# An LSTM with a residual on one core: VectorE's loop in nested four-step turns, and an interleaved row order

## The chip, the cores and the metric

One core of a Trainium2 chip runs the whole program. The metric is the device time of one execution in microseconds (us); lower is better. TensorE does the matrix products (PE), VectorE the elementwise work (DVE), ScalarE the tanh and the copies (ACT), and SyncE issues the transfers (SP). PEld is TensorE's weight load.

## What is computed

An LSTM over 512 steps, batch 8, input and state width 512, whose hidden states are added to its input:

```python
xW = jnp.einsum('ntd,dg->ntg', x, Wx) + b          # x: (8, 512, 512), Wx: (512, 2048)
def step(carry, xw_t):
    prev_h, prev_c = carry
    a = xw_t + prev_h @ Wh                          # Wh: (512, 2048), prev_h: (8, 512)
    i, f, o = sigmoid(a[:, :Hd]), sigmoid(a[:, Hd:2*Hd]), sigmoid(a[:, 2*Hd:3*Hd])
    g = jnp.tanh(a[:, 3*Hd:])
    next_c = f * prev_c + i * g
    next_h = o * jnp.tanh(next_c)
    return (next_h, next_c), next_h
out = x + hs
```

Each step needs the state of the step before, so 512 short rounds over several engines follow one another.

## The kernel before

**Numbers.** Each fp32 operand is split into two fp16 parts (`wh_hi` and `wh_lo`, and the two parts of h in `h_win`), scaled by powers of two that the setup finds from the largest entries (`most_parts`, `power_of`, `scale_of`).

**Blocks, turns, chunks.** A block is 16 steps (32 blocks), a turn is 4 steps (4 turns in a block). In each turn TensorE also makes one chunk of the input projection (a quarter of a block, `p_proj`). VectorE scales it and adds the bias into `staged` (`evacuate`, L629), and SyncE moves it with four DMAs of 128 KB (`place_seeds`, L274) into `seeds`, a ring from which ScalarE copies each step's starting sums into the PSUM banks `rec[0]` and `rec[1]` (`seed`). A DMA of `place_seeds` writes 8 rows (partitions) that lie next to each other, 16 KB into each, in pieces of 1 KB. Chunks are made six turns ahead (`FIRST = 6`): six in the setup, the rest in the loop.

**A step.** The hidden state is cut into two halves (`cut` 0 and 1). TensorE adds the recurrent products on top of the seeds (`recur`, L350, 128 matmuls a step). VectorE then turns the sums by a 32x32 transpose (`turn_gates`, L755), adds the two fp16 parts' rows (`sum_gates`, L762), ScalarE takes the tanh of all gates (L526), VectorE forms the products and the new cell (L770, L778), ScalarE the tanh of the cell (L532), and VectorE the new h twice, as fp16 and as fp32, and their difference (L792, L793, L799). TensorE's next step waits for `s_h[0]` (the difference of half 0), and later for `s_h[1]`. Semaphores such as `s_turned` and `s_gates` count both halves, so VectorE holds two turn numbers in registers.

**Extra work of VectorE in a block.** After a step's own twelve instructions come, by the step's place: a piece of the low part of x (L609), the residual add (`add_x`, L635), at step 10 the largest entry of a whole x block (L654, `most_now`), at step 14 the scale from it, and at the end of each turn the chunk's evacuation (L629).

**Loops.** VectorE's and ScalarE's loop bodies hold a whole block, 16 steps written out. There are seven such loops in a row (`BLOCK_SEGMENTS`), for blocks 0, 1 to 11, 12 to 27, 28, 29, 30 and 31; the second and the third differ in one wait (325 and 326 instructions of VectorE). TensorE's loop body holds one turn, in four loops (`TURN_SEGMENTS`) that change at turns 4, 116 and 122.

**Setup.** SyncE loads Wx, h0, four x blocks, Wh, b and twelve more x blocks. VectorE finds the largest entries, the scales are spread over the partitions by TensorE (`broadcast_powers`, L367 and L369, once for Wx, h0 and once for Wh), and the projections of the first chunks, their seeds and the product of h0 (L350 into `p_set`, bank `p`) follow. VectorE's L749 adds that product to the seeds of step 0, which opens the recurrence.

Of the kernel before, what the change touches and what calls it, by code (L numbers as in the profile page):

```python
# [27 lines left out]
def lstm_residual_kernel(nc, x, h0, wx, wh, b, out):  # L28
    fp32, fp16, i32 = mybir.dt.float32, mybir.dt.float16, mybir.dt.int32
    ALU = mybir.AluOpType  # L30
    ACT = mybir.ActivationFunctionType
    AX = mybir.AxisListType
# [23 lines left out]
    FIRST = QUADS + 2  # L56
# [3 lines left out]
    LANDED = 16 * Q * 2  # L60
    GC = Q * N
    WINDOW = 5 * N
# [19 lines left out]
    with ctx:  # L82
# [27 lines left out]
        staged = [sb(f"staged{j}", [P, COLS], fp32) for j in range(QUADS)]  # L110
# [4 lines left out]
        h_now = [sb(f"h_now{i}", [P, K, N], fp32) for i in range(2)]  # L115
# [19 lines left out]
        x_scale = sb("x_scale", [P, SCALED], fp32)  # L135
        x_unit = sb("x_unit", [P, 2], fp32)
        unit_now = sb("unit_now", [P, 1], fp32)
        most_now = sb("most_now", [P, 1], fp32)
        power_new = sb("power_new", [P, 1], fp32)
        power_held = sb("power_held", [P, 1], fp32)  # L140
# [23 lines left out]
        def window(win, k, q):  # L164

            at = (Q - 1 - q) * N
            return win[:, k, at:at + ROWS]

        def parts_of(win, slices, part):
            at = (1 + 2 * part) * N  # L170
            return win[:, slices, at:at + N]

        def seeds_at(step):
# [26 lines left out]
        s_x_most = sem("x_most")  # L200
        s_x_clamped = sem("x_clamped")
        s_x_power = sem("x_power")
        s_x_held = sem("x_power_held")
# [9 lines left out]
        s_seed_in = [sem(f"seed_rows_landed{j}") for j in range(QUADS)]  # L213
        s_bank_set = sem("bank_bits_set")
        s_seeded = sem("seeded")
        s_turned = sem("products_turned")
        s_rec = [sem(f"rec{v}") for v in range(C)]
        s_h = [sem(f"h{v}") for v in range(C)]
        s_summed = sem("summed_ready")
        s_gates = sem("gates_ready")  # L220
        s_products = sem("products_ready")
        s_cell = sem("cell_ready")
        s_tanh_c = sem("tanh_c_ready")
        s_h_made = sem("h_made")
# [7 lines left out]
        PROJ, HALF_PROJ, XT, NEXT, LATE, OUT = 1, 2, 4, 8, 16, 32  # L232
        late = XRING - SCALED
        last_next, last_xt = BLOCKS - SCALED, BLOCKS - AHEAD
        BLOCK_SEGMENTS = [(0, 1, PROJ | XT | NEXT), (1, late, PROJ | XT | NEXT | OUT), (late, last_next, PROJ | XT | NEXT | LATE | OUT),
                          (last_next, last_xt, PROJ | XT | OUT), (last_xt, BLOCKS - 2, PROJ | OUT),
                          (BLOCKS - 2, BLOCKS - 1, HALF_PROJ | OUT), (BLOCKS - 1, BLOCKS, OUT)]
# [3 lines left out]
        def projects(parts, group):  # L241
            return parts & PROJ or (parts & HALF_PROJ and group < 2)

        def chunk_block(blk, group):

            return blk + (FIRST + group) // QUADS

# [4 lines left out]
        def _(sp):  # L252
# [15 lines left out]
            def place_seeds(chunk, j, slot):  # L268
# [13 lines left out]

            for chunk in range(FIRST + QUADS):
                place_seeds(chunk, chunk % QUADS, chunk // QUADS * ST)
            for first, end in ((1, XRING + 1), (XRING + 1, BLOCKS - 2)):
                with sp.Fori(first, end) as blk:
                    slots = [sp.snap(((blk + i) % RING_BLOCKS) * ST) for i in (1, 2)]
                    for group in range(GROUPS):
                        if group == GROUPS - 1:
                            store(blk - 1)  # L290
                            if end == XRING + 1:

                                sp.wait_ge(s_x_in, 16 * blk)
                                sp.dma_start(x_rows[:, ds((blk - 1) % XRING, 1), :].rearrange("p s d -> p (s d)"),
                                             x[:, ds((blk - 1 + XRING) * ST, ST), :]).then_inc(s_x_in, 16)
                        place_seeds(blk * GROUPS + (FIRST + group), (FIRST + group) % QUADS, slots[chunk_block(0, group) - 1])
            for group in range(2):
                place_seeds((BLOCKS - 2) * GROUPS + FIRST + group, (FIRST + group) % QUADS, (BLOCKS - 1) % RING_BLOCKS * ST)
# [7 lines left out]
        def _(pool):  # L306
# [5 lines left out]
            nc.gpsimd.memset(x_scaled[:, :], 0.0).then_inc(s_x_in, 16)  # L312
# [5 lines left out]
        def _(pe):  # L318
# [53 lines left out]
            for blk in range(AHEAD):  # L372
                pe.wait_ge(s_x_scaled, (blk + 1) * PIECES)
                transpose_x(XT_BANKS[blk], staged[blk])

            broadcast_powers(2)
# [7 lines left out]
            for k in range(K):  # L384

                pe.wait_ge(s_wx_split, k + 1)
# [13 lines left out]
            pe.wait_ge(s_seeded, 1)  # L400
# [12 lines left out]
            for first, end, parts in TURN_SEGMENTS:  # L413
                with pe.Fori(first, end) as turn:
# [5 lines left out]
                    for u in range(UNROLL):  # L420
# [3 lines left out]
                        pe.wait_ge(s_seeded, pe.snap(steps * C - 1))  # L424
# [3 lines left out]
                        pe.wait_ge(s_seeded, pe.snap(steps * C))  # L428
# [37 lines left out]
        def _(act):  # L466
# [15 lines left out]
            def seed(cut, step):  # L482
                nc.scalar.activation(rec[cut][:, 0:HALF], seeds_at(step)[:, cut * HALF:(cut + 1) * HALF],  # L483
                                     ACT.Copy).then_inc(s_seeded, 1)
# [6 lines left out]
            for blk in range(AHEAD):  # L491
                scale_x(staged[blk][:, :], blk * D, x_scale[:, blk:blk + 1], PIECES)
# [30 lines left out]
            def tanh_gates(cut, turn):  # L523

                act.wait_ge(s_summed, turn)
                nc.scalar.activation(gates[cut][:, 0:GATES * GC], summed[cut][:, :], ACT.Tanh,  # L526
                                     scale=unit_reg).then_inc(s_gates, 1)

            def tanh_cell(cut, turn):

                act.wait_ge(s_cell, turn)
                nc.scalar.activation(tanh_c[cut][:, :], gates[cut][:, GATES * GC:(GATES + 1) * GC], ACT.Tanh,  # L532
                                     scale=0.5).then_inc(s_tanh_c, 1)

            def keep_h(step, u):
# [5 lines left out]
                                     h_win[u % 2][:, :, N:].rearrange("p k (s z) -> p k s z", s=2)[:, :, :, 0:N],  # L541
# [8 lines left out]
            for first, end, parts in BLOCK_SEGMENTS:  # L550
                with act.Fori(first, end) as blk:
# [4 lines left out]
                    for group, u in itertools.product(range(GROUPS), range(UNROLL)):  # L556
                        at = group * UNROLL + u
                        step = step0 + at
                        turns = [step * C + cut + 1 for cut in range(C)]
                        if at == ST - 1 and not end == BLOCKS:  # L560

                            for j in range(QUADS):
                                act.wait_ge(s_seed_in[j], (blk + 2) * LANDED)
                        tanh_gates(0, turns[0])
                        seed(0, step + 1)
                        tanh_gates(1, turns[1])
# [335 lines left out]
```

## Time and profile before

| | |
|---|---|
| median of 3 runs | 2073.05 us (2070.63 to 2073.16) |
| the profiled execution's own time | 2061.55 us |
| its span, first to last instruction | 2059.7 us |
| TensorE busy | 1451.7 us, 70% |
| VectorE busy | 1388.7 us, 67% |
| ScalarE busy | 943.7 us, 46% |
| the chain that ended last | PE 48%, DVE 31%, issue 10%, ACT 7%, DMA 2% |
| start of the recurrence (L749) | 98.46 us into the span |

No engine is full. The chain of waits is the view to start from: it goes back from the last instruction to whatever released it, so its shares add up to the span. "Issue" in it is time in which an engine waited for nothing that the profile shows.

### The profile page before, as it was taken

Reading aid. Unit: us, or ns where it says so; the run is one execution under the profiler, and the core shown is the slowest. Engines: PE = TensorE matmul, PEld = TensorE weight load, DVE = VectorE, ACT = ScalarE, POOL = GpSimd, SP = SyncE. Lnnn points to the kernel's source line nnn. Section 1 sums busy time; section 2 is a strip of 40 time slices with the busy share of each in tenths; the row PEclk is TensorE's granted clock in tenths of the full one; section 3 lists DMA queues with packets and bytes.
Section 4 is the critical chain, followed back from the end, with each engine's and each line's share of the span. In section 5 each row is a group of like instructions: output and inputs, shape, how many; then the busy total and the mean of one; then the engine's idle time right before and its main releaser. Section 6 shows DMA issues by size and latency. Waiting matters only on the chain.

```text
span 2059.7 us, 157758 instructions
## 1 busy us (share of the span) xinstructions
PE 1451.7 (70%) x67598; PEld 1108.6 (54%) x67598; DVE 1388.7 (67%) x7779; ACT 943.7 (46%) x3846; POOL 1.2 (0%) x9
## 2 busy tenths in 40 slices
PE   1467777777777777777777777777777777777754
PEld 1245555555555555555555555555555555555554
DVE  7257777777777777766666766667666667676665
ACT  2234444445444445444444444444444444444443
POOL 0000000000000000000000000000000000000000
PEclk8699999999999999999999999999999999999999
DMA  7422323332333333323332222332232232232310
GB/s 264 51 34 35 49 43 48 44 41 41 47 45 47 45 47 46 45 33 46 44 44 44 37 38 37 41 41 36 37 41 36 37 46 36 34 43 37 42 21 11
DMA packets 79767, 94.48 MB, mean 46 GB/s; under 512 B 4760, under 2 KB 70296, under 8 KB 78496
## 3 DMA queue, kind: packets, MB, share of 16 engines
q1 hardware_dynamic: 79648, 93.36, 30.7%
q14 instruction: 101, 0.83, 0.2%
q8 instruction: 18, 0.29, 0.1%
HBM read 17.84 MB, written 8.39 MB: 13 GB/s over the span
## 4 chain that ended last, share of the span: by engine, by line
PE 48%; DVE 31%; issue 10%; ACT 7%; DMA 2%; SPq 1%; DVEq 1%; ACTq 0%
PE rec L350 47%; DVE turned L755 8%; ACT gates L526 7%; DVE summed L762 6%; DVE products L770 6%; DVE h_win L799 3%; DVE h_win L792 2%; DVE h_now L793 2%; DVE gates L778 2%; DMA seeds<-staged 1%; DMA x_rows<-in_x_dram 1%; SPq L274 1%; PE p_proj L337 0%; DVE most_parts L654 0%; DVEq L806 0%
## 5 line engine op out<-in xcount | busy, mean ns | idle before, releaser
L350 PE MATMUL rec<-wh_parts,h_win 128*32 128x128 f16 x65536 | 1024.2, 221 | 551.7 <-DVE h_win L799 510.7
L350 PEld LDWEIGHTS rec<-wh_parts,h_win 128*32 128x32 f16 x65536 | 948.1, 98 | 728.9 <-ACT rec L483 710.9
L755 DVE STREAM_TRANSPOSE turned<-rec 128x128 f32<-128x128 f32 x1024 | 324.8, 317 | 339.1 <-PE rec L350 248.1
L526 ACT ACTIVATE gates<-summed 128x64 f32<-128x64 f32 x1024 | 262.4, 256 | 584.9 <-DVE summed L762 584.9
L540 ACT ACTIVATE b_raw_then_rows<-h_win 128x64 f16 (+1 forms) x512 | 249.1, 487 | 317.6 <-DVE h_win L799 317.6
L770 DVE SCALAR_TENSOR_TENSOR products<-gates 128x48 f32<-128x48 f32 x1024 | 207.9, 203 | 123.7 <-ACT gates L526 120.9
L483 ACT ACTIVATE rec<-seeds 128x128 f32 (+1 forms) x1026 | 269.7, 263 | 37.1 <-DVE seeds L749 37.1
L532 ACT ACTIVATE tanh_c<-gates 128x16 f32<-128x16 f32 x1024 | 212.0, 207 | 131.8 <-DVE gates L778 131.8
L762 DVE TENSOR_TENSOR summed<-turned 128x64 f32<-128x64 f32 x1024 | 228.2, 223 | 23.3 <-issue 3.9
L792 DVE TENSOR_TENSOR h_win<-products,tanh_c 128x16 f16<-128x16 f32 x1024 | 176.0, 172 | 80.9 <-ACT tanh_c L532 80.9
L337 PE MATMUL p_proj<-wx_hi,xt_hi 128*128 (+1 forms) x496 | 194.9, 393 | 0.0
L799 DVE TENSOR_TENSOR h_win<-h_now,h_win 128x16 f16<-128x16 f32 x1024 | 179.1, 175 | 17.5
L337 PE MATMUL p_proj<-wx_lo,xt_hi 128*128 (+1 forms) x496 | 190.0, 383 | 0.0
L337 PE MATMUL p_proj<-wx_hi,xt_lo 128*128 (+1 forms) x496 | 190.0, 383 | 0.0
L778 DVE SCALAR_TENSOR_TENSOR gates<-products 128x16 f32<-128x16 f32 x1024 | 172.4, 168 | 0.0
L793 DVE TENSOR_TENSOR h_now<-products,tanh_c 128x16 f32<-128x16 f32 x1024 | 172.3, 168 | 0.0
L629 DVE SCALAR_TENSOR_TENSOR staged<-p_proj,unit_now,bias_rows 128x512 f32<-128x512 f32 x122 | 91.6, 751 | 6.6
L337 PEld LDWEIGHTS p_proj<-wx_hi,xt_lo 128*128 (+1 forms) x496 | 48.9, 99 | 59.9 <-issue 2.5
L337 PEld LDWEIGHTS p_proj<-wx_hi,xt_hi 128*128 (+1 forms) x496 | 47.5, 96 | 52.8 <-issue 1.8
L337 PEld LDWEIGHTS p_proj<-wx_lo,xt_hi 128*128 (+1 forms) x496 | 49.0, 99 | 0.9
L635 DVE SCALAR_TENSOR_TENSOR b_raw_then_rows<-p_out,x_rows 128x128 f32 (+1 forms) x125 | 36.9, 295 | 15.0 <-PE p_out L331 1.3
L473 ACT ACTIVATE x_scaled<-x_rows,scale_new 128x128 f32 (+1 forms) x115 | 46.1, 401 | 0.2
(113 smaller groups left out, 339.4 us busy)
## 6 DMA issues: line engine op xcount, KB each, us to landing
seeds<-staged SPq DMA_DIRECT2D x512, 128.0 KB
x_rows<-in_x_dram SPq DMA_DIRECT2D x32, 256.0 KB
out_dram<-b_raw_then_rows SPq DMA_DIRECT2D x32, 256.0 KB
seeds<-in_L_cond_Wx_dram SPq DMA_DIRECT2D x4, 1024.0 KB, 7.9
seeds<-in_L_cond_Wh_dram SPq DMA_DIRECT2D x4, 1024.0 KB, 19.7
b_raw_then_rows<-in_L_cond_b_dram SPq DMA_DIRECT2D x1, 1024.0 KB, 24.0
h_rows<-in_cond_dram SPq DMA_DIRECT2D x1, 16.0 KB
```

What stands on the lines that cost most here:

```text
L337: m = nc.tensor.matmul(bank[:, :].rearrange("p (s g f) -> p s g f", s=K, g=GATES), xt[:, k, ds(x_at, P)], quad_columns(w, k, w_at), start= ...
L350: m = nc.tensor.matmul(to[j * ROWS:(j + 1) * ROWS, :].rearrange("p (g f) -> p g f", g=GATES), window(win, k, q), by_gate(w)[:, k, :, q * C ...
L483: nc.scalar.activation(rec[cut][:, 0:HALF], seeds_at(step)[:, cut * HALF:(cut + 1) * HALF], ACT.Copy).then_inc(s_seeded, 1)
L526: nc.scalar.activation(gates[cut][:, 0:GATES * GC], summed[cut][:, :], ACT.Tanh, scale=unit_reg).then_inc(s_gates, 1)
L540: nc.scalar.activation(h_hist[:, ds(at * K, K), :, :, ds(step % ST, 1)].rearrange("p k s b t -> p k s (b t)"), h_win[u % 2][:, :, N:].rear ...
L755: nc.vector.transpose(turned[u % 2][:, cut * GATES:(cut + 1) * GATES, :], rec[cut][:, 0:HALF].rearrange("p (g f) -> p g f", g=GATES)).then ...
L762: nc.vector.tensor_tensor(summed[cut][:, :].rearrange("p (g r) -> p g r", g=GATES), both[:, :, 0:GC], both[:, :, GC:2 * GC], ALU.add).then ...
L770: nc.vector.scalar_tensor_tensor(products[cut][:, :], gate[:, 0:3 * c], 1.0, gate[:, 3 * c:6 * c], ALU.add, ALU.mult).then_inc(s_products, 1)
L778: nc.vector.scalar_tensor_tensor(gates[cut][:, 4 * c:5 * c], products[cut][:, c:2 * c], 0.5, products[cut][:, 0:c], ALU.mult, ALU.add).the ...
L792: nc.vector.tensor_tensor(high, o3, tanh3, ALU.mult)
L793: nc.vector.tensor_tensor(whole, o3, tanh3, ALU.mult).then_inc(s_h_made, 1)
L799: nc.vector.tensor_tensor(low, whole, high, ALU.subtract).then_inc(s_h[cut], 1)
```

## The change

- **VectorE's loop.** Each block loop now holds an inner loop of three turns (four steps written out) and the fourth turn behind it. A block's body is 170 instructions of VectorE in place of 325, and has six loops in place of seven (`LATE` is gone). Addresses of `staged`, the output and x are worked out from registers in each turn.
- **Rows batch first.** In each strip of 32 rows the row is now `4 * batch + 2 * q + part`, where it was `8 * (2 * part + q) + batch`. So `sum_gates` adds rows 0, 2, 4.. to rows 1, 3, 5.. of `turned`; the two fp16 parts of h lie next to each other in `h_win`, each batch four elements on; `new_h` and `split_h` write `h_win` with the half's two slices innermost; and each DMA of `place_seeds` writes 8 rows that are 4 apart. Sizes and pieces stay.
- **Semaphores per half.** `s_seeded`, `s_turned`, `s_summed`, `s_gates`, `s_products`, `s_cell`, `s_tanh_c` and `s_h_made` are one for each half; each waits for the step's number.
- **Seeds.** `FIRST` is 5: chunk 4 is evacuated after L749's add, and the others one turn later. One semaphore counts the seeds of chunks 4 and up, so the evacuation of a chunk now waits until the chunk before it has landed (before: the chunk four before).
- **x scale in pieces.** A quarter of x's largest entry in each turn (128 columns), a small reduce over the four, then as before. `power_new` and `power_held` are gone.
- **Setup.** VectorE takes h0's largest entry after Wx's. TensorE's second `broadcast_powers` stands after the first half of the projections. The first evacuation also waits for all x loads.

```diff
-    FIRST = QUADS + 2
+    FIRST = QUADS + 1
-    WINDOW = 5 * N
+    WINDOW = ROWS + 2
...
-            at = (Q - 1 - q) * N
+            at = 2 * (Q - 1 - q)
             return win[:, k, at:at + ROWS]
...
-                        row = j * ROWS + (part * Q + q) * N
-                        sp.dma_start(seeds[row:row + N, ds(slot, ST), :], staged[j][:, q * C * HALF:(q + 1) * C * HALF]
-                                     ).then_inc(s_seed_in[j], 16)
+                        row = j * ROWS + Q * q + part
+                        sp.dma_start(seeds[row:(j + 1) * ROWS:SPREAD, ds(slot, ST), :],
+                                     staged[:, j * COLS + q * C * HALF:j * COLS + (q + 1) * C * HALF]).then_inc(done, 16)
...
-            broadcast_powers(2)
...
+                if k == 2:
+                    broadcast_powers(2)
...
-                                        both[:, :, 0:GC], both[:, :, GC:2 * GC], ALU.add).then_inc(s_summed, 1)
+                                        both[:, :, 0:ROWS:2], both[:, :, 1:ROWS:2], ALU.add).then_inc(s_summed[cut], 1)
...
-                nc.vector.tensor_tensor(high, o3, tanh3, ALU.mult)
-                nc.vector.tensor_tensor(whole, o3, tanh3, ALU.mult).then_inc(s_h_made, 1)
+                nc.vector.tensor_tensor(high, o_gate.rearrange("p (b s) -> p b s", s=Q),
+                                        tanh_c[cut][:, :].rearrange("p (b s) -> p b s", s=Q), ALU.mult)
+                nc.vector.tensor_tensor(h_now[u % 2][:, cut, :], o_gate, tanh_c[cut][:, :], ALU.mult).then_inc(s_h_made[cut], 1)
...
+            dve.wait_ge(s_x_rest, X_LOADED)
             dve.wait_ge(s_bias_rows, 1)
...
+            dve.wait_ge(s_unit, 1)
+            evacuate(QUADS, 0, 0, PROJ_BANKS[0], unit_now[:, 0:1])
...
+                one_step(dve.snap(step0 + 4), 3)
+                if parts & PROJ or parts & LAST_PROJ and not last:
+
+                    dve.wait_ge(s_seed_in, landed(turn + (FIRST - 1)))
...
             for first, end, parts in BLOCK_SEGMENTS:
                 with dve.Fori(first, end) as blk:
...
+                    with dve.Fori(0, GROUPS - 1) as group:
+                        four_steps(blk, group, parts, False)
+                    four_steps(blk, GROUPS - 1, parts, True)
```

VectorE at the end of a block and the head of the next, before (ISA is a group of register operations):

```order
L799 TENSOR_TENSOR h_win<-h_now,h_win 128x2x8
L625 REGISTER_ALU
L629 SCALAR_TENSOR_TENSOR staged<-p_proj,unit_now,bias_rows 128x512
L806 REGISTER_ALU
L806 COMPARE_AND_BRANCH
```
```order
L806 ISA
L812 ISA
L754 ISA
L755 STREAM_TRANSPOSE turned<-rec 128x128
L760 ISA
L762 TENSOR_TENSOR summed<-turned 128x64
```

The branch goes back over 16 steps to the three register groups, once in a block. After the change the same place of the third inner turn and the head of the fourth reads:

```order
L791 TENSOR_TENSOR h_win<-h_now,h_win 128x8x2
L859 ISA
L627 REGISTER_ALU
L628 ISA
L628 SCALAR_TENSOR_TENSOR staged<-p_proj,unit_now,bias_rows 128x512
L869 REGISTER_ALU
L869 COMPARE_AND_BRANCH
L751 ISA
L752 STREAM_TRANSPOSE turned<-rec 128x128
L759 TENSOR_TENSOR summed<-turned 128x64
L752 STREAM_TRANSPOSE turned<-rec 128x128
```

There is a branch behind every turn, more register work ahead of the evacuation, and none left between the first transpose and its sum.

TensorE in the setup, before, from x's last transposes to the first projections:

```order
L321 MATMUL rec<-ident,staged 128x128 x4
L367 MATMUL p_scale<-ident,most 4x128
L369 MATMUL p_scale<-top_diag,ones 128x4
L381 MATMUL rec<-ident 128x128 x2
L337 MATMUL p_proj<-wx_hi,xt_hi 128x512
```

And after (L370 and L372 are L367 and L369 of before; 24 rows of the projections' first half stand ahead of them, of which the last three are shown):

```order
L340 MATMUL p_spare<-wx_hi,xt_hi 128x512
L340 MATMUL p_spare<-wx_lo,xt_hi 128x512
L340 MATMUL p_spare<-wx_hi,xt_lo 128x512
L370 MATMUL p_scale<-ident,most 4x128
L372 MATMUL p_scale<-top_diag,ones 128x4
L340 MATMUL p_proj<-wx_hi,xt_hi 128x512
```

Half of the projections no longer stands behind Wh's largest entry.

## Rows read from the trace of the kernel before

**Rows 1.** The cores' view: span, mean granted TensorE clock.

```profile
core 0: 2059.7 us, clock 0.976
```

**Rows 2.** The chain around one step: start us, us, what (x is instructions).

```profile
1018.08 2.00 PE rec L350 x128
...
1020.10 0.33 DVE turned L755
...
1020.45 0.23 DVE summed L762
...
1021.73 1.99 PE rec L350 x128
```

**Rows 3.** The timeline of VectorE: first transposes of blocks 2, 12 and 27.

```profile
233.16 0.32 DVE L755 STREAM_TRANSPOSE turned<-rec 128x128 f32<-128x128 f32 x1 [0.38 <-PE rec L350]
...
819.22 0.32 DVE L755 STREAM_TRANSPOSE turned<-rec 128x128 f32<-128x128 f32 x1 [0.23 <-PE rec L350]
...
1754.84 0.32 DVE L755 STREAM_TRANSPOSE turned<-rec 128x128 f32<-128x128 f32 x1 [2.96 <-issue]
```

**Rows 4.** DMA queues from 300 to 700 us, then from 900 to 1300 us.

```profile
DMA packets 16619, 17.85 MB, mean 45 GB/s; under 512 B 983, under 2 KB 14828, under 8 KB 16619
...
q1 hardware_dynamic: 16619, 17.85, 32.2%
...
q14 instruction: 31, 0.25, 0.3%
```

**Rows 5.** Waits of the whole run: who waited for what, us, times, longest.

```profile
DVE turned L755 <- issue: 44.5, 15, 3.2
...
PE rec L350 <- issue: 15.5, 4, 8.8
```

**Rows 6.** The chain from setup to step 3 (L504 and L350 into p: timelines).

```profile
47.53 0.58 PE p_scale L369 x2
...
52.47 0.65 PE p_spare L337 x3
...
52.88 0.71 ACT L504 ACTIVATE bias_rows<-b_raw_then_rows,bias_unit 128x512 f32<-128x512 f32 x1
...
59.05 1.42 DVE staged L629 x2
60.58 0.66 SPq L274
...
71.40 3.61 PE L350 MATMUL p<-wh_parts,h_win 128*32 128x128 f16 x128 [5.33 <-DVE wh_parts L740]
...
76.48 21.86 DMA seeds<-staged
...
98.46 0.49 DVE seeds L749
...
106.80 8.85 issue
...
125.26 1.62 issue
```

**Rows 7.** DMA rate in 40 slices of the stretch 59.8 to 71.4 us.

```profile
GB/s 0 0 0 0 35 74 145 230 57 53 56 46 56 92 60 57 46 53 49 53 60 92 60 49 46 53 53 49 71 88 53 50 49 56 49 53 78 81 53 42
```

**Rows 8.** The chain at the end of a block, VectorE's branch.

```profile
408.05 0.06 DVEq L806
408.10 0.25 issue
```

**Rows 9.** The page's groups: count, then busy us, mean ns, idle before.

```profile
L526 ACT ACTIVATE gates<-summed 128x64 f32<-128x64 f32 x1024 | 262.4, 256 | 584.9 <-DVE summed L762 584.9
L540 ACT ACTIVATE b_raw_then_rows<-h_win 128x64 f16 (+1 forms) x512 | 249.1, 487 | 317.6 <-DVE h_win L799 317.6
...
L762 DVE TENSOR_TENSOR summed<-turned 128x64 f32<-128x64 f32 x1024 | 228.2, 223 | 23.3 <-issue 3.9
...
L793 DVE TENSOR_TENSOR h_now<-products,tanh_c 128x16 f32<-128x16 f32 x1024 | 172.3, 168 | 0.0
```

More of the change, by code:

```diff
@@ L109, in lstm_residual_kernel @@
         out_rows = shared[:, 2 * D:4 * D].rearrange("p (s d) -> p s d", s=2)
-        staged = [sb(f"staged{j}", [P, COLS], fp32) for j in range(QUADS)]
+        staged = sb("staged", [P, QUADS * COLS], fp32)
         bias_rows = sb("bias_rows", [P, GATES * H], fp32)
@@ L113, in lstm_residual_kernel @@
         xt_lo = sb("xt_lo", [P, K, XT_RING * P], fp16)
-        h_now = [sb(f"h_now{i}", [P, K, N], fp32) for i in range(2)]
+        h_now = [sb(f"h_now{i}", [P, C, Q * N], fp32) for i in range(2)]
         h_win = [sb(f"h_win{i}", [P, K, WINDOW], fp16) for i in range(2)]
@@ L266, in _, with place_seeds @@
                 load_x(blk, s_x_rest)
-            def place_seeds(chunk, j, slot):
+            def place_seeds(chunk, j, slot, done):
                 sp.wait_ge(s_evac, chunk + 1)
@@ L281, in store @@
                              out_rows[:, ds(blk % 2, 1), :].rearrange("p s d -> p (s d)")).then_inc(s_stored, 16)
-            for chunk in range(FIRST + QUADS):
-                place_seeds(chunk, chunk % QUADS, chunk // QUADS * ST)
+            for chunk in range(QUADS):
+                place_seeds(chunk, chunk, 0, s_seed_first)
+            for chunk in range(QUADS, FIRST + QUADS):
+                place_seeds(chunk, chunk % QUADS, chunk // QUADS * ST, s_seed_in)
             for first, end in ((1, XRING + 1), (XRING + 1, BLOCKS - 2)):
@@ L685, in _ @@
             chain(i)
+            dve.wait_ge(s_small_t, 1)
+            most_of(most[:, H0:H0 + 1], p_set[:, 0:K * N], AX.X)
             w_whole(WX)
@@ L774, in new_cell @@
                 c = GC
[L776 removed]
+                dve.wait_ge(s_products[cut], turn)
                 nc.vector.scalar_tensor_tensor(gates[cut][:, 4 * c:5 * c], products[cut][:, c:2 * c], 0.5,
[L779 to L784 removed]
@@ new lines, in split_h, with one_step @@
+            def split_h(cut, turn, u):
+                high, low = [batch_first(parts_of(h_win[u % 2], slice(cut, K, C), part)) for part in range(2)]
+                dve.wait_ge(s_h_made[cut], turn)
+                nc.vector.tensor_tensor(low, h_now[u % 2][:, cut, :].rearrange("p (b s) -> p b s", s=Q), high,
+                                        ALU.subtract).then_inc(s_h[cut], 1)
+            def one_step(turn, u):
+                turn_gates(0, turn, u)
+                sum_gates(0, turn, u)
+                turn_gates(1, turn, u)
+                cell_products(0, turn)
+                sum_gates(1, turn, u)
+                new_cell(0, turn)
+                cell_products(1, turn)
+                new_h(0, turn, u)
+                new_cell(1, turn)
+                split_h(0, turn, u)
+                new_h(1, turn, u)
+                split_h(1, turn, u)
```

244 lines of the change are left out of this document (104 added, 140 removed).

## The prediction

> **What bounds the kernel now.** The cores' view gives a span of 2059.7 us at a mean clock of 0.976 [rows 1]; the profiled execution took 2061.55 us, the median of the runs is 2073.05 us. I read the chain first. One step is a ring: TensorE's 128 matmuls take 2.00 us, then transpose, sum, tanh, products, h, and TensorE starts again 3.65 us later (1021.73 - 1018.08) [rows 2]. 512 steps of 3.65 us are 1869 us. The other 191 us are the setup (98.46 us to the add that opens the recurrence [rows 6]) and whatever comes between steps. So three things can move the time: the ring, the gaps between steps, and the setup.
>
> The timeline of VectorE dates the blocks. Blocks 2 to 11 take (819.22 - 233.16) / 10 = 58.61 us each, which is 16 steps of 3.65 and 0.2 us. Blocks 12 to 26 take (1754.84 - 819.22) / 15 = 62.37 us each, though their work is the same [rows 3]. The waits name the place: the first transpose of a block waits for "issue" 15 times, 44.5 us in all, 3.2 us at most [rows 5]. The DMA view gives the reason. From 300 to 700 us every packet is one of q1 (16619 of 16619); from 900 to 1300 us there are 31 packets of instructions [rows 4]. So the body of 16 steps stays on the engine in the loop of blocks 1 to 11, and in the next loop, one instruction longer and placed elsewhere, part of it is loaded again in every block while VectorE stands.
>
> **VectorE's loop.** The body of a block shrinks from 326 to 170 instructions and all of blocks 1 to 27 runs in one loop. A body that stayed at 325 should stay at 170 wherever it begins. That takes away the whole excess of blocks 12 to 26: 15 x (62.37 - 58.61) = **-56.4 us**. It is more than the 44.5 us of waiting, since slow steps follow the stalls. Bounds: 0 if half the code is still reloaded, -60 with block 27.
>
> What the new loops cost: a taken branch is 0.06 us and 0.25 us of issue [rows 8], and register work follows. All of it runs on the sequencer while the evacuation is under way, and before it costs 0.2 us a block (58.61 against 16 x 3.65). An inner turn's head has 5 register operations where the block's head had 16, so I take the three inner turns as hidden. The outer turn has one branch more, but less register work; I take 0.1 us more. 31 x 0.1 = **+3 us**; bounds 0 and, if each of the three other turns costs 0.2 us too, +19 us. The quarter reduces, the dynamic addresses of add_x and the scale's chain stand in the time in which TensorE runs its 2.00 us and VectorE has nothing to do; without that cover each would cost some 0.1 us a block. The semaphores per half take register operations out between transpose and sum, where the gap is 0.02 us already (1020.45 - 1020.10 - 0.33) [rows 2]: nothing.
>
> **The row order in the ring.** The row order touches three instructions on the ring, by stepping single elements: the sum reads 64 fp32 elements as every other word, the fp16 product and the difference write 16 elements that each hop. No instruction of VectorE before does that. From below the cost is 0. From above the nearest row is ScalarE's L540, which scatters 64 fp16 elements: 487 ns against 256 ns for 64 packed ones in L526, 3.6 ns an element [rows 9]. On VectorE a packed element costs (223 - 168) / 48 = 1.15 ns [rows 9]. For the two h instructions, whose elements hop far, I take twice the packed price, an extra 16 x 1.15 = 18 ns each, 37 ns a step, x 512 = **+19 us** (0 to 59 us). For the sum I take nothing: its two inputs together read the same words as before, in order. That is a choice, and a rival below. TensorE's weight loads still read 32 packed columns, from another offset: 0.
>
> **The seeds' transfers.** In a burst the queue moves 145 to 230 GB/s, then it falls to about 57 [rows 7]. A chunk is 0.52 MB, so 9.2 us, and four of them one after another hold up the start: L749 waits for the DMA chain of 21.86 us [rows 6]. Packets of one DMA all go to 8 neighbouring rows. The burst shows that the engines can move four times as much as the destination drains. With rows 4 apart the destination is spread, and I take SyncE's issue as the limit, 0.69 us a DMA with its gap [rows 6].
> The Trainium skill (SBUF - State Buffer, "Door 1: The DMA port swizzle") says that four neighbouring partitions share one port of about 27 GB/s, so 8 neighbours reach two ports and 8 rows at a step of 4 reach eight; the measured 57 GB/s is two ports' worth. By it a chunk's data would take 2.4 us.
>
> **Setup.** The bias rows are ready at 52.88 + 0.71 = 53.6 us. Before, projections end just ahead of 59.05 us, the first evacuation [rows 6]. After, half of them are done while VectorE still searches Wh, and the other half, 8 groups of 0.65 us, follows the power's broadcast (47.53 + 0.58): 53.3 us. So the evacuation starts at 53.6 us, 5.4 us earlier. The product of h0 starts 12.35 us after the evacuation as before (71.40 - 59.05) and takes 3.61 us: it is done at 69.6 us. Seeds: 54.3 us, 16 DMAs x 0.69 us, some 2 us to land: 67.4 us. That is under the product, which is late next. L749 at 69.7 us in place of 98.46: **-28.7 us**. Bounds: if the transfers keep 57 GB/s, only -5.4 us; if TensorE is late with its second broadcast at the low clock, some 2 us less. The new wait for x's loads: the queue is empty at 59.8 us [rows 7], and I take it as empty at 53.6 us too; if not, up to 6 us of this gain go. Taking h0's entry after Wx's leaves the same work ahead of the scales: 0.
>
> **TensorE's own code.** TensorE waits for "issue" four times, 15.5 us [rows 5]: 8.85 us right after the start and 1.62 us two steps on [rows 6]. The long one lies under the seeds of chunk 5, the short ones under no transfer. I take it that loads of instructions queue behind the choked seeds. With those gone the two long ones (8.85 and about 4.2) shrink to the short one's 1.6: **-9.8 us** (0 to -12).
>
> **FIRST = 5 and the new wait.** ScalarE needs the next block's seeds three steps and a half after the evacuation, some 11.6 us, and every chunk must have landed when the next is evacuated, 14.6 us later; behind ScalarE's wait stand the tanh and with them the ring. At 57 GB/s landing takes about 11 us after the evacuation, so the cover is 0.6 us thin; at the spread rate it is ample. Cost 0. If the cover were gone, each 1 us would cost 31 us.
>
> **The sum.** -56.4 + 3 + 19 - 28.7 - 9.8 = -72.9 us; 2059.7 becomes 1986.8 us, the execution 1988.6 us. The median lay 11.5 us above the profiled execution. If the instruction stalls are worse there, that part goes too; if not, it stays. I take a third of it: **1992 us**.
>
> **Rivals.**
> *A, the sum pays too.* Reading every other word at half rate costs 64 x 1.15 = 74 ns a step, in the ring: x 512 = +38 us, 2030 us. For: it is a real change of each port's pattern. Against: no row. Chance 0.2.
> The Trainium skill (Vector Engine (DVE) Microarchitecture Reference, "Measured stream behaviour on trn2") says that a port keeps its rate only for runs of two adjacent words, and lists 1.75 to 2.5 ns a column for single words that hop against 1.05; as an estimate from those figures, 64 elements would cost 45 to 93 ns, +23 to +48 us. No run here shows it yet.
> *B, the transfers stay slow.* The limit is not the neighbouring rows but the eight pieces of a DMA. Then the setup saves 5.4 us and TensorE's waits stay: +33 us, 2025 us. For: the rate is flat over all of [rows 7] after the burst. Against: the burst itself. Chance 0.12.
> *C, the reloads stay.* The branches every four steps keep loading instructions: the 56.4 us do not go, 2048 us. Against it: ten blocks with a branch each and not one instruction packet [rows 3, 4]. Chance 0.05.
> *D, slower.* VectorE's stepped elements cost what ScalarE's do, 3.6 ns: (64 + 16 + 16) x 3.6 = 346 ns a step in place of 37, x 512 = +158 us: 2150 us. It decides from 0.19 us a step on, where the 92 us saved elsewhere are eaten up. For: the only row with scattered elements says so. Against: that is another engine, and elements 32 bytes apart. Chance 0.09.
>
> **The numbers.** Forecast 0.54 with its own range 1968 to 2012 us (h free; the turns at 0.2 us); A 0.2, B 0.12, C 0.05, D 0.09. The range of 1968 to 2034 us takes in A and B and leaves out most of C, D and A with B. A change within 0.2% could not be told from none. All but D, and A with B, are faster: faster 0.89, same 0.02, slower 0.09.
>
> **What would show it.** No packets of instructions between 300 and 1700 us, and blocks 2 to 26 equal to within 0.1 us: the loop. The period of a step at 3.69 us: the row order; 3.76 is A, about 4 is D. L762's mean at 223 ns or 297 ns tells the forecast from A directly. L749 near 70 us, and the burst's rate held over a chunk: the ports; near 93 us is B. TensorE's "issue" under 6 us: its code. A block longer than 16 periods by more than 0.4 us: the branches. The prediction is wrong above all if the step's period moves by more than 0.05 us, since 512 steps multiply it.

## The result: 1990.28 us, 3.9% less, and the profile after

The changed kernel takes 1990.28 us (median of 4 runs, 1989.24 to 1991.36); the kernel before, on the same chip, 2071.84 us. The ratio is 0.961, with a 95% interval of 0.9592 to 0.9626. The forecast was 1992 us. The profiled execution took 1989.24 us, against 2061.55 us before.

The cores' view (span, mean granted TensorE clock), against [rows 1]: the span is 72.2 us shorter; the forecast's sum said 72.9.

```profile
core 0: 1987.5 us, clock 0.993
```

**The ring.** The chain around one step (start us, us, what, x instructions), against [rows 2]:

```profile
1021.47 2.00 PE rec L353 x128
1023.49 0.32 DVE turned L752
1023.93 0.15 DVE summed L759
...
1024.85 0.19 DVE h_win L791
1025.18 2.00 PE rec L353 x128
```

TensorE starts again after 25.18 - 21.47 = 3.71 us, where it was 3.65. The page's groups (count, then busy us, mean ns, idle before) say which instruction grew. Before, the two writers of `h_win` and, for comparison, [rows 9] for the sum and `h_now`:

```profile
L792 DVE TENSOR_TENSOR h_win<-products,tanh_c 128x16 f16<-128x16 f32 x1024 | 176.0, 172 | 80.9 <-ACT tanh_c L532 80.9
...
L799 DVE TENSOR_TENSOR h_win<-h_now,h_win 128x16 f16<-128x16 f32 x1024 | 179.1, 175 | 17.5
```

And after, the same view:

```profile
L783 DVE TENSOR_TENSOR h_win<-products,tanh_c 128x16 f16<-128x16 f32 x1024 | 232.8, 227 | 52.4
L791 DVE TENSOR_TENSOR h_win<-h_now,h_win 128x16 f16<-128x16 f32 x1024 | 237.2, 232 | 17.5
L759 DVE TENSOR_TENSOR summed<-turned 128x64 f32<-128x64 f32 x1024 | 228.9, 224 | 17.4
...
L785 DVE TENSOR_TENSOR h_now<-products,tanh_c 128x16 f32<-128x16 f32 x1024 | 172.6, 169 | 0.0
```

The sum pays nothing for reading every other word (224 against 223 ns). Each writer of `h_win` pays 55 to 57 ns for 16 elements, 3.5 ns each. Only one of the two lengthens the ring. VectorE's timeline (start us, us, engine, line) shows why: `h_now` (L785) starts 0.08 us behind the high part (L783), long before that has ended, and it is `h_now` for which the difference waits (`h_now` ends at 1021.06, the high part at 1021.03, the difference starts at 1021.09).

```profile
1020.81 0.22 DVE L783 TENSOR_TENSOR h_win<-products,tanh_c 128x16 f16<-128x16 f32 x1
1020.89 0.17 DVE L785 TENSOR_TENSOR h_now<-products,tanh_c 128x16 f32<-128x16 f32 x1
...
1021.09 0.23 DVE L791 TENSOR_TENSOR h_win<-h_now,h_win 128x16 f16<-128x16 f32 x1
```

**The blocks.** First transposes of blocks 2, 12 and 28 on VectorE's timeline, against [rows 3]:

```profile
198.44 0.32 DVE L752 STREAM_TRANSPOSE turned<-rec 128x128 f32<-128x128 f32 x1
...
792.65 0.32 DVE L752 STREAM_TRANSPOSE turned<-rec 128x128 f32<-128x128 f32 x1
...
1743.31 0.32 DVE L752 STREAM_TRANSPOSE turned<-rec 128x128 f32<-128x128 f32 x1
```

Both stretches give (792.65 - 198.44) / 10 = (1743.31 - 792.65) / 16 = 59.42 us a block. The stalled blocks of 62.37 us are gone. In the DMA view of 900 to 1300 us, against [rows 4], all packets are q1's, and q1's share of the engines in 300 to 700 us fell from 32.2% to 15.1% for the same data:

```profile
DMA packets 16065, 16.93 MB, mean 42 GB/s; under 512 B 944, under 2 KB 14657, under 8 KB 16065
...
q1 hardware_dynamic: 16065, 16.93, 14.4%
```

The waits (who for what, us, times, longest), against [rows 5], have no row of the transpose waiting for "issue" any more, and TensorE's fell from 15.5 us to 3.6:

```profile
DVE turned L752 <- PE rec L353: 122.6, 261, 2.8
...
PE rec L353 <- issue: 3.6, 3, 1.5
```

**Setup.** The chain, against [rows 6], and the DMA rate in 40 slices of 54.6 to 69.1 us, against [rows 7]:

```profile
51.18 2.57 ACT bias_rows L507 x4
...
53.83 2.73 DVE staged L628 x4
56.55 9.57 DVE wh_parts L738 x8
...
66.17 3.63 PE p L353 x128
...
69.83 0.49 DVE seeds L744
...
78.71 1.48 issue
...
89.32 1.54 issue
```
```profile
GB/s 0 0 0 31 76 186 105 96 170 195 164 164 169 181 189 161 178 184 192 178 195 178 184 192 192 189 192 192 192 192 189 195 184 184 220 186 99 31 25 0
```

L744 (L749 before) stands at 69.83 us in place of 98.46. No transfer is in the chain now; in front of L744 stands the product of h0. The seeds move at about 190 GB/s, where they crept at 57. That is the rate at which SyncE issues: its 16 DMAs of 128 KB took 10.9 us, 0.68 us each, the pace of its first ones in [rows 6]. TensorE's waits at its first steps are 1.48 and 1.54 us, where the first was 8.85.

### The profile page after: what moved, and what is told of

Same layout as the page of the kernel before. It is cut to its first block, busy times and chain, and to the rows that moved or that the text cites. A ratio compares the mean times of both kernels' runs of the same rounds, so it can differ in the third digit from the quotient of the medians.

```text
span 1987.5 us, 156983 instructions
## 1 busy us (share of the span) xinstructions
PE 1437.5 (72%) x67598; PEld 1097.7 (55%) x67598; DVE 1460.3 (73%) x7860; ACT 943.9 (47%) x3846; POOL 1.2 (0%) x9
## 4 chain that ended last, share of the span: by engine, by line
PE 52%; DVE 34%; ACT 7%; issue 6%; DMA 1%; SPq 0%; DVEq 0%; ACTq 0%
PE rec L353 52%; DVE products L767 9%; DVE turned L752 8%; ACT gates L529 7%; DVE h_win L791 5%; DVE summed L759 4%; DVE h_win L783 4%; DVE gates L775 2%; DMA x_rows<-in_x_dram 1%; DVE h_now L785 1%; DVE wh_parts L738 0%; DVE wx_lo L597 0%; DVE most_parts L653 0%; PE p L353 0%; DVE staged L628 0%
## 5 line engine op out<-in xcount | busy, mean ns | idle before, releaser
L353 PE MATMUL rec<-wh_parts,h_win 128*32 128x128 f16 x65536 | 1013.4, 220 | 497.4 <-DVE h_win L791 492.1
L353 PEld LDWEIGHTS rec<-wh_parts,h_win 128*32 128x32 f16 x65536 | 938.2, 97 | 674.0 <-issue 672.0
L783 DVE TENSOR_TENSOR h_win<-products,tanh_c 128x16 f16<-128x16 f32 x1024 | 232.8, 227 | 52.4
L791 DVE TENSOR_TENSOR h_win<-h_now,h_win 128x16 f16<-128x16 f32 x1024 | 237.2, 232 | 17.5
L785 DVE TENSOR_TENSOR h_now<-products,tanh_c 128x16 f32<-128x16 f32 x1024 | 172.6, 169 | 0.0
L628 DVE SCALAR_TENSOR_TENSOR staged<-p_proj,unit_now,bias_rows 128x512 f32<-128x512 f32 (+1 forms) x124 | 93.1, 751 | 11.4
L611 DVE TENSOR_TENSOR xt_lo<-p_xt,xt_hi 128x128 f32 x116 | 33.8, 292 | 21.1 <-issue 17.5
```

What stands on the lines that cost most here:

```text
L353: m = nc.tensor.matmul(to[j * ROWS:(j + 1) * ROWS, :].rearrange("p (g f) -> p g f", g=GATES), window(win, k, q), by_gate(w)[:, k, :, q * C ...
L783: nc.vector.tensor_tensor(high, o_gate.rearrange("p (b s) -> p b s", s=Q), tanh_c[cut][:, :].rearrange("p (b s) -> p b s", s=Q), ALU.mult)
L791: nc.vector.tensor_tensor(low, h_now[u % 2][:, cut, :].rearrange("p (b s) -> p b s", s=Q), high, ALU.subtract).then_inc(s_h[cut], 1)
```

## The experiments

Four questions: what stalled VectorE's loop, what made the transfers fast, what the row order costs and where, and what the order in setup is worth. Several kernels below only push VectorE's code to another place, by memsets of one element in setup. Where no ratio to the kernel before is given, the kernel ran once.

**1. Was it the place of the loop's body?** The kernel before, with 61 and with 100 memsets:

```diff
+            for pad in range(61):
+                nc.vector.memset(summed[pad // 64][:, pad % 64:pad % 64 + 1], 0.0)
             chain(nc.vector.memset(most[:, :], 1.0))
```

> The kernel before with 61 one-element memsets of VectorE put ahead of the first chained memset of the setup, where VectorE waits for loads anyway; nothing else. They move all later code of VectorE by 61 instructions. Theory 'place': what decides whether a 325-instruction body stays on the engine is where it begins in the program, in lines of 256 instructions of which two are held. The loops of blocks 1 to 11 and 12 to 27 begin at instructions 380 and 708 of the built program and end at 705 and 1034: two lines and three. Shifted by 61 both lie in two lines. Expected: no instruction packets from 300 to 1700 us, blocks 12 to 26 at 58.6 us like blocks 2 to 11, span about 2059.7 - 56 = 2003 us. Theory 'wait' (the LATE wait on s_x_in, or the x loads, makes the blocks long): blocks 12 to 26 stay at 62.4 us, span 2060 us.

> The same with 100 memsets. Theory 'place': the loop of blocks 1 to 11 now crosses into a third line (instructions 480 to 805) and that of blocks 12 to 27 lies in two (808 to 1134), so the stalls move: blocks 2 to 11 at about 62.4 us, blocks 12 to 26 at 58.6 us, span about 2060 - 56 + 41 = 2045 us. Theory 'wait': nothing moves.

Measured: 2043.04 us with 61, 2141.02 us with 100. With 61, blocks 12 to 26 became free (58.65 us each), but blocks 1 to 10 now took 62.3 us. With 100, blocks 1 to 10 took 65.7 us and blocks 12 to 26 62.5 us: both loops stall, the first twice in each block. The waits of the first and, behind it, of the second:

```profile
DVE turned L757 <- issue: 28.7, 10, 3.0
```
```profile
DVE turned L757 <- issue: 72.7, 25, 3.1
DVE summed L764 <- issue: 35.9, 10, 4.7
```

So the stall moves with the place, by one-element memsets that cost next to nothing themselves: 98 us lie between two kernels that differ in 39 of them. Both numbers of the expectations missed, since they had the wrong loops stalling: that it is a matter of place held, at which places did not. The rival of both, that the wait on x makes the blocks long, is refuted: the second loop, which holds that wait, is free with 61.

**2. Or its size?** The changed kernel with the 16 steps of a block written out again (a body of 300 instructions of VectorE; the one before had 325 or 326), at its own place, and pushed by 120:

```diff
-                    with dve.Fori(0, GROUPS - 1) as group:
-                        four_steps(blk, group, parts, False)
-                    four_steps(blk, GROUPS - 1, parts, True)
+                    for group in range(GROUPS):
+                        four_steps(blk, group, parts, group == GROUPS - 1)
```

> The changed kernel with VectorE's loop as 16 written-out steps again (the inner loop undone; rows, semaphores, seeds, setup as changed). A block's body is 300 instructions, from 371 to 671 of the program, in two lines. Theory 'place': no reloads; blocks as in the changed kernel but for the turns' branches, 59.4 us within 0.2 us; span 1987 +-5 us. Theory 'size' (a body of this length is reloaded in every block whatever its place): blocks 1 to 27 at about 63 us, span about 2090 us.

> e3_flat with 120 memsets ahead, so that the body of blocks 1 to 27 lies in three lines (instructions 491 to 791). Theory 'place': all blocks 1 to 27 pay about 3.8 us as blocks 12 to 26 of the kernel before did, at 63.2 us each, span about 1987 + 27 x 3.8 = 2090 us, slower than the kernel before. This is what the nested loop guards against. Otherwise as e3_flat, 1987 us.

Measured: 1988.28 and 1987.48 us, 59.39 us a block in both. The nested turns by themselves give nothing at this place (1988.28 against 1990.28 us): the body would not have stalled unnested either. The 120 memsets did not bring the stall that was expected, so the idea of where a body stalls had to be made over.

**3. The new idea, and a place chosen by it.** Counted in the built programs, the bodies began at these instructions of VectorE:

| kernel, loop | length | begins at | plus 26, mod 128 | extra us a block |
|---|---|---|---|---|
| before, blocks 1 to 11 | 325 | 380 | 22 | 0 |
| before, blocks 12 to 27 | 326 | 708 | 94 | 3.8 |
| 61 memsets, first, second | 325, 326 | 441, 769 | 83, 27 | 3.7, 0 |
| 100 memsets, first, second | 325, 326 | 480, 808 | 122, 66 | 7.1, 3.9 |
| written out | 300 | 371 | 13 | 0 |
| written out, 120 memsets | 300 | 491 | 5 | 0 |

A packet of instructions is 8 KB, by [rows 4] 0.25 MB in 31, and an instruction has 64 bytes in the program, so a packet is 128 instructions. Suppose that a body runs free as long as it lies on three such stretches, and is loaded again when it lies on four. With one unknown offset of the program against the stretches (21 to 31 instructions; 26 in the table) all eight bodies (the expectation below counts seven) fall in place: one of 325 is free up to 59 in the fourth column, one of 300 up to 84. Among stretches whose size is a power of two, from 16 to 512 instructions, with any number of them held and any offset, no other choice fits the eight; two stretches of 256, the idea behind the first expectations, do not. The 31 packets of [rows 4] in 400 / 62.37 = 6.4 blocks are about five a block, and four stretches hold the body: all of it is loaded again, not a part of it as the prediction said. The offset was fitted, so a body of 300 was then put where it ought to stall, at instruction 464 (106 in that column), between the two free ones:

```diff
+            for pad in range(93):
+                nc.vector.memset(summed[pad // 64][:, pad % 64:pad % 64 + 1], 0.0)
```

> The changed kernel with VectorE's 16 steps written out again (a body of 300 instructions), and 93 memsets of one element ahead of its loop, so that the body begins 93 instructions later than in e3_flat and 27 earlier than in e4_flat_shift120, which both showed no stall. Theory (pages: VectorE keeps three stretches of 128 instructions, aligned to 128, and stalls when a body lies on four): the seven bodies seen so far are told apart by where they begin modulo 128 with one offset of 21 to 31 instructions; a body of 300 then stalls when it begins at 60 to 97 modulo 128, and this one begins at 80. So each of 26 blocks shows instruction packets again and is 2.5 to 7 us longer: 2055 to 2170 us. Rival (size: 300 instructions fit wherever they lie, 325 do not always): no instruction packets in the loop, 59.4 us a block, 1988 us.

Measured: 2080.94 us, in the forecast range; 62.95 us a block, 3.6 more than at the other two places. The waits and, behind them, the DMA queues from 900 to 1300 us:

```profile
DVE turned L754 <- issue: 60.2, 26, 2.5
```
```profile
q1 hardware_dynamic: 14960, 15.73, 13.4%
q14 instruction: 30, 0.25, 0.2%
```

A stalled block loses more than its wait, 2.5 us at most. The windows around one (stretch: its us, PE, PEld, DVE, ACT, POOL busy, then the granted clock as a share of full speed, 2.4 GHz, the DMA engines' share and GB/s) have part of the time right behind it at the lower level of 1.2 GHz; in the stretch with the wait (508 to 515) and through the rest of the block the clock is full:

```profile
508.00:515.00 7.00, 4.91 (x231) 3.53 (x218) 3.55 (x19) 2.55 (x9) 0.00 (x0) 1.00 0.20 68
515.00:519.00 4.00, 1.69 (x65) 1.72 (x69) 2.59 (x15) 1.94 (x8) 0.00 (x0) 0.79 0.36 109
520.00:524.00 4.00, 3.13 (x141) 2.47 (x136) 2.35 (x16) 1.66 (x7) 0.00 (x0) 0.91 0.00 0
524.00:570.00 46.00, 34.71 (x1628) 26.08 (x1616) 34.09 (x188) 22.34 (x94) 0.00 (x0) 1.00 0.12 35
```

The idea forecast this place before it ran, with a range of 2055 to 2170 us. 27 memsets fewer than in a kernel of 1987.48 us cost 93 us.

Then the nested loop with the same 93 memsets:

> The changed kernel with its nested loop, and the same 93 memsets ahead of it as in e8_flat_shift93, where the written-out body stalled in each block. Theory (pages): a body of 171 instructions lies on at most three stretches of 128 wherever it begins, so there are no instruction packets in the loop, 59.4 us a block, and 1990 us. Rival (what stalled in e8 is the shift itself): stalls of some 3.5 us a block here too, 2080 us.

Measured: 1990.78 us, 59.40 us a block. Counted in the built program, the nested body begins at 264 in the changed kernel and at 357 here, 34 and 127 in the fourth column: two stretches and three. By the table's idea a body of 170 instructions never reaches over more than three, so nesting is not faster but should not depend on the place. Two places bear that out; the others were not tried.

**4. What made the transfers fast.** The changed kernel with the pieces of `place_seeds` written to 8 neighbouring rows again. The seeds then lie in the wrong rows and the output is wrong; the work and its amount are the same:

```diff
-                        row = j * ROWS + Q * q + part
-                        sp.dma_start(seeds[row:(j + 1) * ROWS:SPREAD, ds(slot, ST), :],
+                        row = j * ROWS + (part * Q + q) * N
+                        sp.dma_start(seeds[row:row + N, ds(slot, ST), :],
```

> The changed kernel, but place_seeds writes each piece to 8 neighbouring rows of seeds again (the seeds then lie in the wrong rows, so the output is not the reference's; the work is the same). Theory (the spread over rows is what makes the transfers fast): the four chunks of setup go back to about 60 GB/s and the one of a block to about 11 us from the end of its evacuation to landing; the last chunk of setup lands some 22 us later, the first seeds copy (L744) stands at 92 to 94 us instead of 69.8, and the loop, whose period isn't touched, stays at 59.4 us a block: 2013 us. If TensorE's code loads also wait behind these transfers, its first steps show the waits of 9 us at issue that the kernel before had: up to 2020 us. Rival (the transfers are as fast because of what else was reordered in setup): L744 stays near 70 us and the time at 1990 us.

Measured: 2018.95 us, span 2017.2, L744 at 91.45 us: the upper of the two forecasts, with shorter waits of TensorE than the 9 us named there. The chain, and behind it TensorE's waits in the whole run (3.6 us in 3 in the changed kernel):

```profile
70.66 20.70 DMA seeds<-staged
91.45 0.50 DVE seeds L744
...
100.44 4.62 issue
...
114.18 1.80 issue
```
```profile
PE rec L353 <- issue: 11.2, 4, 4.6
```

And the DMA view: 54.6 to 92 us of this kernel, then 54.6 to 69.1 us of the changed kernel. The same 2177 packets take 37 us or 14.5 us:

```profile
DMA packets 2177, 2.11 MB, mean 57 GB/s; under 512 B 128, under 2 KB 2176, under 8 KB 2176
```
```profile
DMA packets 2177, 2.11 MB, mean 146 GB/s; under 512 B 128, under 2 KB 2176, under 8 KB 2176
```

The spread over rows is the whole cause; the number and size of the pieces are the same. It costs 21.6 us up to L744. Two more differences follow from the slow transfers though no line of TensorE changed: block 0 takes 68.77 us in place of 65.24, with a wait at issue of 4.62 us in place of 1.48, and block 29 takes 64.68 in place of 60.19, with a wait at issue of 4.19 us that the changed kernel does not have. That is 21.6 + 3.5 + 4.5 = 29.6 us, and the span grew by 29.7. From block 1 to 28 nothing changed (59.42 us): there the landing, about 11 us after an evacuation again, stays covered.

**5. The order in setup.** TensorE's second `broadcast_powers` ahead of the projections again:

```diff
+            broadcast_powers(2)
+
...
-                if k == 2:
-                    broadcast_powers(2)
```

(The text below names VectorE and the x scale; it is TensorE's second broadcast, of the power of Wh.)

> The changed kernel, but VectorE spreads the powers of the last piece of the x scale ahead of the projections again instead of between them. Theory (the instructions stand on the path to the last chunk): the first seeds copy stands 5.4 us later, at 75.2 us, and the whole time is 1995.7 us. Rival (TensorE's projections or the evacuations wait for something else there, so the order on VectorE is free): L744 at 69.8 us and 1990.3 us.

Measured: 1996.35 us (ratio to before 0.9662, 0.9645 to 0.9678), 6.1 us more than the changed kernel. The chain has the first evacuation at 60.10 us in place of 53.83, since the projections end late:

```profile
60.10 2.73 DVE staged L628 x4
62.83 9.57 DVE wh_parts L738 x8
72.45 3.64 PE p L353 x127
```

**6. What the row order costs.** `new_h` and `split_h` write `h_win` with the batch innermost:

```diff
-                high = batch_first(parts_of(h_win[u % 2], slice(cut, K, C), 0))
+                high = parts_of(h_win[u % 2], slice(cut, K, C), 0)
...
-                nc.vector.tensor_tensor(high, o_gate.rearrange("p (b s) -> p b s", s=Q),
+                nc.vector.tensor_tensor(high, o_gate.rearrange("p (b s) -> p s b", s=Q),
```

(and the same for tanh of c, and for the difference). The expectation speaks of pairs of neighbours; in fact the 8 batches of a slice lie four fp16 elements, 8 bytes, apart, and the slices 136 bytes. The layout in `h_win` stays; only the order of writing changes.

> The changed kernel, but the two instructions that write the step's result into h_win (high, line 783, and the difference low, line 791) take the batch innermost, so their 16 elements a partition are written in pairs of neighbours instead of hopping from row to row; their float32 operands are then read at every second place of each four. Theory (an element that hops in h_win costs about 3.5 ns, and only the difference lies on the ring of a step): both instructions go back from 227 and 232 ns to about 172 and 176, the step's period from 3.709 to 3.652 us, and 512 steps save 29 us: 1961 us. Rival (the strided float32 reads cost what the writes save): both stay near 230 ns, period 3.71, 1990 us. Rival (the longer write was hidden and the 0.06 us came from the nesting or the semaphores): the two instructions get shorter but the period stays at 3.71, 1990 us.

Measured: 1974.6 us, ratio 0.9549 (0.9534 to 0.9564), the fastest kernel here together with the next. The page's groups:

```profile
L783 DVE TENSOR_TENSOR h_win<-products,tanh_c 128x16 f16<-128x16 f32 x1024 | 201.3, 197 | 67.9
...
L791 DVE TENSOR_TENSOR h_win<-h_now,h_win 128x16 f16<-128x16 f32 x1024 | 205.7, 201 | 17.5
```

TensorE's starts in the chain, three steps apart:

```profile
1001.25 2.00 PE rec L353 x128
...
1012.28 2.00 PE rec L353 x128
```

Half of what was expected: each instruction is 30 ns shorter and not 55. The period is 11.03 / 3 = 3.68 us; the middle value over the steps of blocks 2 to 9 is 3.678, against 3.709 in the changed kernel, 0.031 less. That it fell by one instruction's 31 ns and not by two shows that the high part's is hidden. 512 x 0.031 = 16 us; the medians differ by 15.7.

What keeps the other 25 ns? To tell the strided float32 reads from the 8-byte steps in `h_win`, `h_now` was written in the same order, so that the difference reads it in one run:

```diff
-                nc.vector.tensor_tensor(h_now[u % 2][:, cut, :], o_gate, tanh_c[cut][:, :], ALU.mult).then_inc(s_h_made[cut], 1)
+                nc.vector.tensor_tensor(h_now[u % 2][:, cut, :].rearrange("p (s b) -> p s b", s=Q),
+                                        o_gate.rearrange("p (b s) -> p s b", s=Q),
+                                        tanh_c[cut][:, :].rearrange("p (b s) -> p s b", s=Q), ALU.mult).then_inc(s_h_made[cut], 1)
```

> e5_inner, but h_now is also written with the batch innermost, so that the difference on the ring reads it in one run and no longer at every second place; the instruction that writes h_now then has the strided float32 reads of its two inputs. Theory (e5 got back 30 of the 55 ns because the float32 reads at every second place cost the rest): the difference (L791 in the changed kernel) falls from 201 to about 175 ns, and h_now (L785), which also lies on the ring, rises from 168 to about 195: period 3.675 us, 1974.6 us as e5. Rival (a strided read is free, the rest is the 8-byte step of the fp16 writes and of the fp16 read of the high part): both stay at 201 and 168 ns, 1974.6 us too. If the difference falls and h_now does not rise: 3.65 us a step, 1961 us.

Measured: 1972.91 us, ratio 0.9537 (0.9524 to 0.955); not to be told from the one before. Its groups on the page:

```profile
L793 DVE TENSOR_TENSOR h_win<-h_now,h_win 128x16 f16<-128x16 f32 x1024 | 205.1, 200 | 17.5
...
L785 DVE TENSOR_TENSOR h_now<-products,tanh_c 128x16 f32<-128x16 f32 x1024 | 173.1, 169 | 0.0
```

The difference stays at 200 ns without its strided float32 read, and `h_now` stays at 169 ns with two of them. So the reads are free, and the 25 ns belong to the fp16 elements in `h_win`, 8 bytes apart. Whether the writing of `h_win` or, in the difference, the reading of it costs them isn't told apart for L793; the high part only writes there, and it has the same extra of 25 ns.

## Why the prediction was right, and where it was not

| term of the sum (span) | forecast us | measured us |
|---|---|---|
| stalls in blocks 12 to 26 | -56.4 | -56.4 |
| branches, ends of blocks | +3 | about -4.4 |
| row order in the ring | +19 | +30 |
| setup to L744 | -28.7 | -28.6 |
| TensorE's own code | -9.8 | about -12 |
| sum | -72.9 | -72.2 (the terms: -71.4) |

**The stalls** went as forecast; blocks 2 to 28 differ by 0.03 us at most. But the reason given ("a body that stayed at 325 should stay at 170 wherever it begins") was only half the story: 325 did not stay at every place, nor did 300; 170 did at both places tried. And the gain does not come from the nesting: at its own place the unnested body of the changed kernel is free too. What took the stalls away here is that blocks 1 to 27 share one loop and where that loop begins. By the table a body of 325 would be free at instruction 371 as well (13 in the fourth column), though that was not run. The nesting guards against other places.

**The branches** were the one term with the wrong sign. A block is 16 periods and 59.42 - 16 x 3.709 = 0.07 us, where it was 58.61 - 16 x 3.65 = 0.2. That is about 0.14 us less in each of 31 blocks, in place of 0.1 more. The three inner turns are hidden, as taken. The written-out loop has 59.39 us a block, so nesting costs 0.03 us, and the 0.14 us come from something else in the same lines, the reduced register work at the block's head most likely; no run separates it.

**The row order** failed by size. The forecast had two instructions of 18 ns each on the ring; the runs show 57 ns on one of them. The extra price of an element was the upper bound's (3.5 ns, and ScalarE's 3.6 in [rows 9]) and not the 1.15 taken, and that the high part lies beside `h_now` was overlooked: the chain should have been read for which of the two the difference waits for. The two errors offset each other in part: at the measured price for both instructions it would have been +57 us. The period is 3.71 and not 3.69 us.

**Rival A** (the sum pays too) is refuted by 224 ns. The Trainium skill (Vector Engine (DVE) Microarchitecture Reference, "Measured stream behaviour on trn2") says that a port keeps its rate only for runs of two adjacent words; the estimate made from it was 45 to 93 ns more for this instruction. The trace shows 1 ns, and `h_now` in the last experiment shows 0 for 16 elements, so here the measurement decides. **Rival D** was right on the element's price for writes into `h_win` and wrong on the rest of its sum: one instruction of 16 elements pays on the ring, not three with 96.

**Rival B** is refuted by L744 at 69.83 us, and the undoing of the rows alone brings 91.45 back. By the Trainium skill (SBUF - State Buffer, "Door 1: The DMA port swizzle") 8 neighbouring rows reach two ports of about 27 GB/s, 54 together; the 57 GB/s over 37 us agree with it. **Rival C** is refuted as it was stated: no reloads remained.

**Setup** is right to 0.1 us: the bias rows at 53.75 (53.6 forecast), the product done at 69.80 (69.6). Here, too, one part was mis-sized: the last seeds landed at 69.1 us, not 67.4; had they come 0.7 us later, they and not the product would have held up L744. The order of the projections was worth 6.3 us there (5.4 forecast), the rows 21.6.

**TensorE's code.** That its loads queue behind the choked seeds was an assumption; the experiment with neighbouring rows brings waits back with no change on TensorE (11.2 us in place of 3.6; block 0 +3.5 us, block 29 +4.5), so it holds for that part. The two packets of TensorE's code within these waits took 2.0 and 1.9 us, all its others 0.9 to 1.5. The whole gain, from 15.5 to 3.6 us of waits, was somewhat larger than the term. The long wait in block 0 came back as 4.62 us and not as 8.85, so about 4 us of the 12 went for another reason. The likely one is `FIRST` = 5: one chunk fewer is under way at the start, and the slow transfers run on for 10 us behind L744 in the experiment, for some 15 us behind L749 in the kernel before. No run separates it.

**From span to median.** The median had lain 11.5 us above the profiled execution, and two thirds of that were expected to go. It is 1.0 us now. Why it was so large before is not settled.

The forecast's 1992 us is 1.7 us off, but three of its terms were off by 11, 7 and 2 us; the ring was dearer and the other two brought more, so they cancelled in large part. That the total is so close is luck.

## What to carry to other kernels

When blocks of equal work take unequal time, look at the instruction packets of each stretch, and then ask not only how long a loop's body is but on how many 8 KB stretches it lies: one that fits at one place cost 4 to 7 us more in each pass at another, and any edit ahead of it can move it there. Spread a DMA's rows over the partitions before anything else in a transfer's shape; it is worth 2.6 times in time here, and it took 7.6 us of TensorE's waits at issue away with it. Price a change of layout at each instruction on the ring by itself: reading float32 at every other word was free, writing fp16 in hops was not, and the order in which the same places are written was worth 16 us.

## What the runs showed of the hardware that was not expected

- VectorE's loop of 300 instructions is free at instructions 371 and 491 and stalls 3.6 us a block at 464. Three stretches of 128 instructions, with an offset of 21 to 31, fit all nine long bodies, eight of them by choice of the offset; that the body at 480 stalls twice (7.1 us) is not explained.
- 16 fp16 elements of `h_win` take 172 ns as runs of 8, 197 at steps of 8 bytes and 227 at hops of 136 bytes: 1.6 and 3.4 ns an element more. 64 float32 pairs read at every other word: 1 ns in all.
- An instruction whose write is longer by 55 ns does not delay the next one on VectorE, which starts 0.08 to 0.09 us after it in either kernel.
